# A sorted mixture of experts in two batches instead of three, its second batch in the order in which slot tiles are begun, its results fetched back token tile by token tile

## The edit

There are two batches, of 4 and 12 token tiles, with 55 and 103 slot tiles. In the second, a slot tile is numbered by the first token tile that puts a row into it, and within a token tile by expert: `order_late` counts the tiles begun, `places_late` turns that into slots, `own_tiles_late` gives the expert of each tile. So the slots of late token tile n lie in the first 6 (n + 1) + 31 slot tiles of the batch (`until`), and its gathers wait only for these. Results are stored in place, in the list that the rows came from. All four groups of the shared expert come before the slot tiles, and their results are added to the tokens on GpSimd before the first gather. The statistics of the final norm move into the loop over slot tiles as far as the sums are complete, the norm's scaling runs on ScalarE behind the loop, and the last two output stores are halved.

The diff, cut to its core:

```diff
-BATCHES = ((0, 3), (3, 13), (13, 16))
+BATCHES = ((0, 4), (4, 16))
...
-    m.outputs = [nc.dram_tensor(f"outputs{b}", [n * P, D], F32, kind="Internal").ap() for b, n in enumerate(SLOT_TILES)]
...
-    EARLY, LATE = (0,), tuple(range(1, LAST + 1))
-    part_of = lambda b: 1 if b in EARLY else 2
+    SPLIT = BATCHES[LAST][0]
+    LATE_TILES = TILES - SPLIT
+    until = lambda n: FIRST[LAST] + TOP_E * (n + 1) + EXPERTS - 1
     batch_of = lambda j: max(b for b in range(LAST + 1) if FIRST[b] <= j)
     pairs = [(b, i, k) for b, (lo, hi) in enumerate(BATCHES[:-1]) for k in range(TOP_E) for i in range(lo, hi)]
     pairs += [(LAST, i, k) for i in range(*BATCHES[LAST]) for k in range(TOP_E)]
-    EARLIER, LATER = (0, 1, 3), (2,)
     pairs_until = lambda b: TOP_E * BATCHES[b][1]
+    pairs_until_unit = lambda u: max(pairs_until(0), TOP_E * (2 * u + 2))
...
-                for u in range(0, UNITS, 2):
-                    wait_normed(sp, s, u + 2)
-                    sp.dma_start(out[:, 2 * u:2 * u + 4, :], m.X[:, 2 * u:2 * u + 4, :]).then_inc(stored, 16)
-                sp.wait_ge(stored, 16 * UNITS // 2)
+                for lo, hi in ((0, 2), (2, 4), (4, 6), (6, 7), (7, 8)):
+                    wait_normed(sp, s, hi)
+                    sp.dma_start(out[:, 2 * lo:2 * hi, :], m.X[:, 2 * lo:2 * hi, :]).then_inc(stored, 16)
+                sp.wait_ge(stored, 16 * 5)
...
-                    pool.indirect_dma_start(yg(n), None, m.outputs[b][:, :],
+                    pool.indirect_dma_start(yg(n), None, m.sorted[b][:, :],
...
-                def bring_batch(b):
+                def tiles_left(until):
                     for r in range(STORES):
-                        pool.wait_ge(left[r], 16 * len(range(r, FIRST[b + 1], STORES)))
-                    for n in range(pairs_until(b - 1) if b else 0, pairs_until(b)):
-                        bring_back(n)
+                        pool.wait_ge(left[r], 16 * len(range(r, until, STORES)))
 
                 pool.wait_ge(m.rows_cleared, 16 * (LAST + 1))
-                spread_batch(0)
-                spread_batch(1)
+                for b in range(LAST + 1):
+                    spread_batch(b)
                 pool.wait_ge(shares_set, 1)
-                pool.wait_ge(added, 2 * len(EARLIER))
-                bring_batch(0)
-                for b in range(2, LAST + 1):
-                    spread_batch(b)
+                pool.wait_ge(added, 2 * GROUPS)
                 for b, (lo, hi) in enumerate(BATCHES):
                     pool.wait_ge(spread[b], 16 * TOP_E * (hi - lo))
-                pool.wait_ge(taken, pairs_until(0))
-                for g in EARLIER:
+                for g in range(GROUPS):
                     for i in range(2):
                         x = m.X[:, 4 * g + 2 * i:4 * g + 2 * i + 2, :].rearrange("p i d -> p (i d)")
                         pool.tensor_tensor(x, x, m.XT[:, i, g * BANK:(g + 1) * BANK], ALU.add).then_inc(based, 1)
-                for b in range(1, LAST + 1):
-                    bring_batch(b)
+                tiles_left(FIRST[LAST])
+                for n in range(pairs_until(0)):
+                    bring_back(n)
+                for i in range(LATE_TILES):
+                    tiles_left(until(i))
+                    for k in range(TOP_E):
+                        bring_back(pairs_until(0) + TOP_E * i + k)
...
+                def positions_late():
+
+                    t.wait_ge(masks, 2)
+                    t.wait_ge(offsets_set, 1)
+                    for n in range(LATE_TILES):
+                        i = SPLIT + n
+                        t.matmul(late_counts[:, n * EXPERTS:].rearrange("p (i e) -> p i e", e=EXPERTS), m.ones16[:, :],
+                                 MASK[:, i:i + 1, :].to_broadcast([P, LATE_TILES - n, EXPERTS]), start=n == 0, stop=n == LATE_TILES - 1)
+                    t.matmul(m.PS[:, POS, SPLIT * EXPERTS:], before16[:, :], MASK[:, SPLIT:, :].rearrange("p i e -> p (i e)"),
+                             start=True, stop=True).then_inc(placed, 1)
+
+                def owners_late():
+
+                    t.wait_ge(owned, 2)
+                    t.matmul(m.PS[0:1, COUNT, 0:P], own[:, 0:1], m.ident[:, :], start=True, stop=True).then_inc(owners, 1)
...
+                gate_up(0, 0, 0)
                 t.wait_ge(narrowed, 3)
                 t.wait_ge(m.ones_set, 1)
-                positions(EARLY)
-                gate_up(1, EARLIER[0], 1)
-                owners_of(EARLY)
-                gate_up(2, EARLIER[1], 0)
-                gate_up(3, EARLIER[1], 1)
+                positions()
+                gate_up(1, 0, 1)
+                owners_early()
+                gate_up(2, 1, 0)
+                gate_up(3, 1, 1)
                 down(0)
-                gate_up(4, EARLIER[2], 0)
-                gate_up(5, EARLIER[2], 1)
+                gate_up(4, 2, 0)
+                gate_up(5, 2, 1)
                 down(1)
-                positions(LATE)
+                positions_late()
+                gate_up(6, 3, 0)
+                gate_up(7, 3, 1)
                 down(2)
-                owners_of(LATE)
+                down(3)
+                owners_late()
...
-                t.wait_ge(prod_done, SHARED * len(EARLIER))
-                t.wait_ge(added, 2 * len(EARLIER))
+                t.wait_ge(prod_done, SHARED * GROUPS)
                 t.wait_ge(m.experts_loaded, 16 * LOADS)
                 for j in range(-2, ALL + 2):
                     if j + 2 < ALL:
                         turn_x(j + 2)
+                    if j == 1:
+                        t.wait_ge(added, 2 * GROUPS)
                     if 1 <= j < ALL + 1:
                         turn_h(j - 1)
                     if 0 <= j + 1 < ALL:
@@ -2107,12 +2120,6 @@
                         t.wait_ge(offsets_set, LAST + 1)
                     if j >= 2:
                         down_tile(j - 2)
-                t.wait_ge(x_ready, ALL)
-                t.wait_ge(h_ready, ALL)
-                t.wait_ge(hT_ready, ALL)
-                for h in range(SHARED):
-                    gate_up(SHARED * len(EARLIER) + h, LATER[0], h)
-                down(len(EARLIER))
...
-                    a.dma_start(m.outputs[b][at:at + P, :], Y[:, j % STORES, :]).then_inc(left[j % STORES], 16)
+                    a.dma_start(m.sorted[b][at:at + P, :], Y[:, j % STORES, :]).then_inc(left[j % STORES], 16)
...
-                for h in range(SHARED):
-                    silu(SHARED * len(EARLIER) + h)
                 load_table(a, m, ACT.Sqrt)
-                for u in range(UNITS + 1):
-                    if u < UNITS:
-                        norm_root(a, m, s, u)
-                    if u >= 1:
-                        norm_second(a, m, s, u - 1)
-                        x = m.X[:, 2 * u - 2, :]
-                        a.activation(x, x, ACT.Identity, bias=s.shift[:, u - 1, 0:1], scale=s.rstd[:, u - 1, 0:1]).then_inc(s.normed_first, 1)
+
+                def normalise(u):
+                    if u < UNITS - 1:
+                        a.wait_ge(s.scaled, u + 1)
+                        x = m.X[:, 2 * u, :]
+                        a.activation(x, x, ACT.Identity, bias=s.shift[:, u, 0:1], scale=s.rstd[:, u, 0:1]).then_inc(s.normed_first, 1)
+                    norm_second(a, m, s, u)
+
+                for u in range(UNITS - 2):
+                    norm_root(a, m, s, u)
+                for u in range(UNITS - 2):
+                    normalise(u)
+                for u in (UNITS - 2, UNITS - 1):
+                    norm_root(a, m, s, u)
+                    normalise(u)
...
+                def rows_of_slots(lo, hi):
+
                     for i in range(lo, hi):
                         dve.mark(v.max(place[:, i, :], V[:, i, :]))
                     dve.wait()
...
+                flat = lambda x: x.rearrange("p i e -> p (i e)")
+                N = LATE_TILES
+
+                def order_late():
+
+                    v.wait_ge(placed, 2)
+                    through = flat(begun[:, 1:, :])
+                    dve.mark(v.memset(begun[:, 0, :], 0.0))
+                    dve.mark(v.memset(opened[:, 0, :], 0.0))
+                    dve.chain(v.tensor_scalar(through, late_counts, 1.0 / P, 127.0 / P - 127.0 / 256, ALU.mult, ALU.add))
+                    dve.chain(v.tensor_scalar(through, through, MAGIC, None, ALU.add))
+                    dve.chain(v.tensor_scalar(through, through, MAGIC, None, ALU.subtract))
+                    dve.chain(v.tensor_tensor(flat(starts[:, 0:N, :]), through, flat(begun[:, 0:N, :]), ALU.subtract))
+                    dve.chain(v.tensor_tensor_scan(flat(order[:, 0:N, :]), flat(starts[:, 0:N, :]), flat(starts[:, 0:N, :]), 0.0, ALU.add, ALU.max))
+                    dve.chain(v.tensor_tensor(flat(key[:, 0:N, :]), flat(order[:, 0:N, :]), flat(starts[:, 0:N, :]), ALU.mult))
+                    for n in range(1, N):
```

(155 more changed lines are left out.)

31 lines of the change are left out of this document (removed).

## The computation

```python
    ...
    def _L1_ffn_ref(x, gate_weight, e_score_correction_bias, experts_gate_up, experts_down, shared_gate_w, shared_up_w, shared_down_w):
        H = 256
        I = 128
        E = 32
        TOP_K = 6
        N_GROUP = 8
        TOPK_GROUP = 4
        SCALE = 2.5
        N_SHARED = 2
        SI = I * N_SHARED
        B, S = (2, 256)
        b, s, h = x.shape
        xf = x.reshape(-1, h)
        T = xf.shape[0]
        logits = xf.astype(jnp.float32) @ gate_weight.astype(jnp.float32).T
        scores = jax.nn.sigmoid(logits)
        sfc = scores + e_score_correction_bias[None, :]
        gs = E // N_GROUP
        group_scores = sfc.reshape(T, N_GROUP, gs).max(axis=-1)
        _, gidx = jax.lax.top_k(group_scores, TOPK_GROUP)
        gmask = jnp.zeros((T, N_GROUP), bool).at[jnp.arange(T)[:, None], gidx].set(True)
        smask = jnp.repeat(gmask, gs, axis=1)
        masked = jnp.where(smask, sfc, 0.0)
        _, topk_idx = jax.lax.top_k(masked, TOP_K)
        tw = jnp.take_along_axis(scores, topk_idx, axis=1)
        tw = tw / (tw.sum(-1, keepdims=True) + 1e-20)
        tw = (tw * SCALE).astype(xf.dtype)
        combine = jnp.zeros((T, E), xf.dtype).at[jnp.arange(T)[:, None], topk_idx].add(tw)

        def expert_step(acc, inp):
            gu, dn, c = inp
            g = xf @ gu[:I].T
            u = xf @ gu[I:].T
            o = jax.nn.silu(g) * u @ dn.T
            return (acc + c[:, None] * o, None)
        routed, _ = jax.lax.scan(expert_step, jnp.zeros_like(xf), (experts_gate_up, experts_down, combine.T))
        sh = jax.nn.silu(xf @ shared_gate_w.T) * (xf @ shared_up_w.T)
        shared_out = sh @ shared_down_w.T
        return (routed + shared_out).reshape(b, s, h)
    x = _layernorm(x + _L0_attn_ref(...), axis=-1)
    x = _layernorm(x + _L0_xattn_ref(...), axis=-1)
    x = _layernorm(x + _L0_ffn_ref(...), axis=-1)
    x = _layernorm(x + _L1_attn_ref(...), axis=-1)
    x = _layernorm(x + _L1_xattn_ref(...), axis=-1)
    x = _layernorm(x + _L1_ffn_ref(x, L1_ffn_gate_weight, L1_ffn_e_score_correction_bias, L1_ffn_experts_gate_up, L1_ffn_experts_down, L1_ffn_shared_gate_w, L1_ffn_shared_up_w, L1_ffn_shared_down_w), axis=-1)
    return x
```

## Where the time went without the edit

| | before |
|---|---|
| median of three runs | 1004.31 us |
| the profiled execution | 1000.57 us, its span 998.8 us |
| TensorE busy | 807.1 us, 81% of the span |
| VectorE busy | 660.5 us, 66% |
| ScalarE busy | 408.6 us, 41% |
| GpSimd busy | 311.3 us, 31% |
| expert gate and up products, 4 per slot tile | x756, 195.7 us |
| scatters | x96, 98.2 us |
| gathers, in the two groups that the page shows | x96, 93.0 us (61.6 + 31.4) |

### Profiler output for the unedited kernel

One profiled execution on the slowest core, in us unless ns is written; L12 is line 12 of the kernel. 1 busy time (PEld: TensorE's weight loads), 2 busy tenths in 40 slices (PEclk: granted clock), 3 DMA queues, 4 the chain that ended last, 5 costly groups with the idle time before them and its releaser, 6 DMA issues. The chain is left out here.

```text
span 998.8 us, 13067 instructions
## 1 busy us (share of the span) xinstructions
PE 807.1 (81%) x3469; PEld 559.2 (56%) x3469; DVE 660.5 (66%) x1552; ACT 408.6 (41%) x962; POOL 311.3 (31%) x274
## 2 busy tenths in 40 slices
PE   7686979818954877765976878999989999999982
PEld 2353434303423755533544655688868888888851
DVE  4888499999998685835897675483325333335666
ACT  5463320210021545224012443266646666666653
POOL 0520012001204000300256102687727700027774
PEclk9897989958997997978997989999989999999996
DMA  7000000000021051000997291378768756568855
GB/s 277 1 0 3 14 0 1 0 0 0 1 84 32 15 170 48 1 0 21 379 409 301 67 426 79 126 234 264 241 171 272 225 162 166 160 191 265 266 171 158
DMA packets 88959, 134.89 MB, mean 135 GB/s; under 512 B 14104, under 2 KB 72280, under 8 KB 87610
## 3 DMA queue, kind: packets, MB, share of 16 engines
q1 hardware_dynamic: 51938, 83.66, 25.5%
q0 software_dynamic: 9216, 25.18, 8.1%
q10 hardware_dynamic: 27736, 25.22, 7.3%
HBM read 68.87 MB, written 65.14 MB: 134 GB/s over the span
## 5 line engine op out<-in xcount | busy, mean ns | idle before, releaser
L2081 PE MATMUL PS<-EW,ex_xgT 128*128 x756 | 195.7, 382 | 0.4 <-ACT ex_xgT L2147 0.4
L2318 DVE TENSOR_TENSOR IV<-IV,PS 128x128 f32<-128x128 f32 x189 | 54.4, 288 | 144.5 <-ACT IV L2153 142.6
L2081 PEld LDWEIGHTS PS<-EW,ex_xgT 128*128 128x128 f32 x756 | 129.5, 191 | 10.8 <-issue 0.9
L1943 POOL DMA_INDIRECT sorted<-X,ex_row x96 | 98.2, 1023 | 80.0 <-DVE ex_row L2241 51.3
L2094 PE MATMUL PS<-EW,IV 128*128 x378 | 113.2, 381 | 0.2 <-DVE IV L2324 0.2
L2147 ACT ACTIVATE ex_xgT<-PS 128x256 f32<-128x256 f32 x189 | 72.5, 384 | 91.0 <-ACT zeros L2159 82.4
L1951 POOL DMA_INDIRECT IV<-outputs,ex_row x64 | 61.6, 963 | 112.5 <-DMA outputs<-zeros 92.1
L2159 ACT ACTIVATE zeros<-PS 128x256 f32<-128x256 f32 x189 | 72.6, 384 | 29.7 <-PE PS L2094 29.3
L2094 PEld LDWEIGHTS PS<-EW,IV 128*128 128x128 f32 x378 | 71.9, 191 | 10.9 <-issue 1.1
L2066 PE MATMUL PS<-ident,ex_xg 128*128 128x128 f32 x378 | 72.6, 274 | 5.3 <-DMA ex_xg<-sorted 4.7
L2324 DVE COPY IV<-PS 128x128 f32<-128x128 f32 x189 | 54.7, 290 | 25.8 <-PE PS L2088 25.0
(11 more groups left out here) (387 smaller groups left out, 1629.5 us busy)
## 6 DMA issues: line engine op xcount, KB each, us to landing
ex_xg<-sorted SPq DMA_DIRECT2D x189, 128.0 KB
outputs<-zeros ACTq DMA_DIRECT2D x189, 128.0 KB
sorted<-zeros SPq DMA_DIRECT2D x2, 6656.0 KB, 41.3
EW<-in_experts SPq DMA_DIRECT2D x8, 1536.0 KB, 20.9
sorted<-zeros SPq DMA_DIRECT2D x1, 11776.0 KB, 48.3
XT<-in_xT SPq DMA_DIRECT2D x4, 512.0 KB, 8.9
X<-in_x SPq DMA_DIRECT2D x4, 512.0 KB, 5.5
out<-X SPq DMA_DIRECT2D x4, 512.0 KB, 3.4
```

What stands on the lines that cost most here:

```text
L1943: pool.indirect_dma_start(m.sorted[b][:, :], bass.IndirectOffsetOnAxis(ap=row[:, i, k:k + 1], axis=0), m.X[:, i, :], None).then_inc(spread ...
L2081: ins = t.matmul(m.PS[:, GB + j % 2, 0:D], XGT[:, j % 2, k, :], weights_of(j, k * D), start=k == 0, stop=k == KD - 1)
L2318: v.tensor_tensor(HG[:, j % 2, :], SG[:, j % 2, :], m.PS[:, 2 + j % 2, P:2 * P], ALU.mult).then_inc(h_ready, 1)
```

## Expected

The prediction took TensorE to bound the kernel from about 616 us on, by number of slot tiles, second-batch start and tail. Last tile -35 and tail -13 us sum to -48 us: 955 us, between 943 and 967.

## On the chip

Run time went down by 5.0%.

The changed kernel took 951.76 us (median of four runs, 951.21 to 959.61), the kernel before 1002.76 us on the same chip (1000.55 to 1009.17). The ratio is 0.950, with a 95% interval of 0.943 to 0.957. The profiled execution after took 951.21 us, its span is 949.4 us against 998.8.

A forecast was written before the change was run, and what follows sets the result against it.

The forecast's parts named there:

- The second batch: TensorE's start on the second batch: predicted at 754.5 us, 25 us later than before, with a short wait.
- the ordering chain on VectorE: Ahead of the second batch's scatters: some twenty operations of 0.2 to 0.6 us, putting the scatters' start at 653.
- The early slot tiles: The 55 first-batch tiles on TensorE: predicted to start about 11 us later, behind the fourth shared group, ending near 749.
- That wait: TensorE's wait for the second batch's scattered rows: predicted short, much as the 4.7 us before.
- 37 tiles fewer: After the second batch's start: 103 tiles instead of 140, 60 us less, so the last tile 35 us earlier.
- The tail: After the last tile: 6 gathers, no shared group; some 24 us instead of 37, 13 us less.
- VectorE's 12 takes: In the tail: 12 takes follow VectorE's scale of unit 6, whose root ScalarE takes only after normalising six units.
- The sum: Whole kernel: 35 us from the earlier last tile and 13 us from the tail, -48 us in all.

## Afterwards

### Why the prediction was right, and which steps were off

The main cause of the measured outcome is the number of slot tiles. A slot tile is one pass of TensorE over 128 rows of the sorted list, whether they hold tokens or not, and the worst case of two batches has 158 of them where three batches have 189. The two traces show it: from the first to the last gate and up product the kernel took 311.7 us before and 262.2 us after, 49.5 us less, at the same 1.62 us per tile. With 31 empty tiles put back, and all else left as changed, that part took 304.9 us and the kernel 1000.51 us, against 951.76 with 158 tiles and 1002.76 before. The shortest executions took 993.4 us with the 31 tiles put back, 951.2 with 158 tiles and 1000.6 before, so the 31 tiles account for 42 of 49 us. They would for 50 (31 x 1.62), but put back in the first batch they also cover the wait at the second one.

The parts of the forecast, one by one:

- The second batch was said to start at 754.5 us behind 72 scatters that begin at 653 and end near 751. It started at 755.4; the scatters began at 655.3 and the last was issued at 750.1. A little off was the ordering chain on VectorE: it took 12.9 us, where the kernel before has 1.8 us, and the scatters began 11.1 us later than before, where I had put 9. The 72 scatters took 94.8 us from first to last (655.32 to 750.12, 71 steps of 1.34 us); the 60 before took 79.9, or 1.35 each (the forecast's 1.33 divides by 60 instead of the 59 steps).
- The early slot tiles were said to start 11 us later than before, behind the shared expert's fourth group. They started 14.5 us later. This cost nothing, as TensorE still ran out of loaded rows 6.15 us before those of the second batch came.
- That wait was forecast as short, much as the 4.7 us before. It was 6.15 us. The forecast took it as given inside its start at 754.5 us and didn't ask what it could be worth. With batches of 5 and 11 token tiles, also 158 slot tiles, six scatters move out of the way and six more early tiles cover the rest, TensorE doesn't wait for rows, and the kernel took 944.97 us, 6.8 us less. Part of it is the clock: in the trace of the changed kernel the granted clock is 0.50 from 754.0 to 757.8 us, behind a gap in which TensorE did nothing, and a tile's gate and up product takes 1.91 us there, against 1.03 us elsewhere, while with 5 and 11 the granted clock is 1.00 in the same stretch. So TensorE ran at 1.2 GHz there and at 2.4 GHz where it is 1.00. The Trainium skill, page "TensorE: Matmul & The Clock Gate", section "What's actually happening", says that the throttled state is the default and activity releases it; the trace agrees.
- From the second batch's start on, 37 tiles fewer were to save 60 us, and the last tile to come 35 us earlier. It came 35.05 us earlier (923.75 instead of 958.80), and from the first product behind the wait to the last one it took 168.4 us instead of 229.0, so 60.6 us less.
- The tail was to shrink by 13 us, from 37 to 24. It shrank by 14.4, from 39.4 to 25.0 us counted from the last gate and up product. The gathers that wait for the last tile are 6 instead of 18 (12 are issued after the last product starts), and the shared group (7 us for its gate and up products alone) is gone from there. The step that held only in part is the reason given for the tail's length, that VectorE's 12 takes (its multiplications and additions of gathered blocks) wait for a root of the final norm which ScalarE takes late. The wait is real, 5.29 us, and the takes follow it back to back. But taking that root first shortened the tail by only 0.2 us, and that kernel's two shortest executions took 951.1 and 951.2 us, like the changed kernel's: the chain of gathers, one each 1.25 us on GpSimd and then 4.0 us to land, ends only 1.6 us ahead of the last take, and with the root first it came 1.4 us later still. Why it did is open. The forecast named the terms of the tail but didn't add them up to 24, so that the number came within 1 us is in part luck. How the 14.4 us divide between the gathers and the shared group was not measured.
- The sum was -48 us; the spans differ by 49.4. From the median of 1004.31 that makes 956, and I named 955; the kernel before had 1002.76 over four runs, and the changed one 951.76.

What the forecast left out is that the new order of the slot tiles carries the gain. With the same 158 tiles in the same two batches, but with the gathers of the second batch all behind its last tile, as a list sorted by expert alone would need, the kernel took 1036.48 us, 3.3% slower than with three batches: the tail was 106.8 us instead of 25.0, at 1.25 us for each gather. The ordering lets the scatters start 11.1 us later and saves 82 us in the tail.

Whether storing the results in place, without the second list, or moving the shared group by itself changes the time was not tried. The tiles' pace (1.62 us) and the gathers' pace (1.25 us) are as before.

### What to carry to other kernels

Where the number of padded tiles is fixed for the worst case, each batch pays its own padding (here 31 tiles of the 128-row kind for one batch less, 1.62 us each, full or empty), so fewer batches save time, but in this kernel only if the results can still be fetched while the rest is computed: number the tiles in the order in which their consumers need them, and let each consumer wait for its prefix. Size the first batch so that its compute covers the scatters of the second: one token tile more (5 and 11) took away a wait of 6 us and the slow clock behind it. A wait on the path, even one seen in the trace, is worth at most the distance to the next chain: that was 1.6 us behind the wait of 5.29 us here, and 0.2 us were measured.

### What the runs showed of the hardware

The wait for the scattered rows cost more than it shows. The row says 6.15 us; taking it away, with batches of 5 and 11 token tiles, gave 7.8 us from first to last product. Part of the difference is the gate and up product right behind it, 1.91 us instead of 1.03; in the kernel before it was 1.98 us, behind a wait of 4.7 us. The windows of the changed kernel around it (us; busy time and counts of each engine; granted clock, DMA share, GB/s):

```profile
740.00:747.00 7.00, 7.00 (x41) 6.10 (x40) 2.49 (x9) 4.40 (x15) 5.47 (x6) 1.00 0.56 193
748.50:754.00 5.50, 0.03 (x1) 0.00 (x0) 0.23 (x1) 0.38 (x1) 3.29 (x5) 0.73 0.37 123
754.00:757.80 3.80, 3.12 (x9) 2.58 (x10) 0.46 (x2) 0.66 (x2) 3.80 (x4) 0.50 0.68 213
758.00:765.00 7.00, 7.00 (x42) 6.16 (x41) 2.40 (x9) 4.45 (x13) 4.54 (x4) 1.00 0.53 146
```

And with 5 and 11 token tiles, the same stretches:

```profile
748.50:754.00 5.50, 5.50 (x32) 4.78 (x31) 1.85 (x7) 3.53 (x11) 5.50 (x6) 1.00 0.53 155
754.00:757.80 3.80, 3.80 (x23) 3.37 (x22) 1.54 (x6) 2.42 (x7) 3.54 (x3) 1.00 0.63 188
```

Most gathers and scatters on GpSimd show as 0.95 to 0.97 us of busy time with 0.30 us between two (some scatters between 665 and 689 us took up to 1.68 us, so the 72 made one step each 1.34 us). Their data come later: the last scatter took 2.41 us from its issue to its landing, gathers in the tail 2.9 to 4.0 us. The Trainium skill, page "Perfetto Trace Analysis", section "DMA Instruction — SWDGE (GPSIMD)", says that the profiler ends such an instruction when its descriptors are made and not when the data have moved; the landing times here agree. With the root of the final norm taken first, the last gathers of the tail took 4.4 to 4.8 us to land instead of 4.0; the reason was not tested. On VectorE the scan over 384 columns took 0.96 us, where an elementwise operation of the same size took 0.56 us.
